# Where ScalarE and GpSimd round one rotated projection at layer 1's first head

## The chip, the cores and the metric

The kernel is one program on one core of a Trainium2 chip. What counts is its device time in microseconds (us). All times below come from runs and from one profiled execution of the kernel before the change. Engine names are those of the profile: PE is TensorE (PEld its weight loads), DVE is VectorE, ACT is ScalarE, POOL is GpSimd, SP is SyncE.

## What is computed

The model has two pre-norm layers over an input of 8 sequences of 512 tokens and width 128. Layer 0 is attention with relative positions and a mixture of experts; layer 1 is attention with rotated queries and keys (16 heads of width 64, causal) and a small feed-forward part. The change is in layer 1's attention alone:

```python
q = split_heads(x @ Wq)
k = split_heads(x @ Wk)
v = split_heads(x @ Wv)
q = apply_rope(q)
k = apply_rope(k)
sim = jnp.einsum('bid,bjd->bij', q, k) * scale
sim = jnp.where(causal[None], sim, -jnp.inf)
attn = jax.nn.softmax(sim, axis=-1)
out = jnp.einsum('bij,bjd->bid', attn, v)
```

Nothing of this arithmetic changes, only the place of one step in two engines' orders.

## The kernel before, in words

The program is written engine by engine: each engine has its own list of instructions, in an order that the loops write out by hand, and the engines wait for each other through counting semaphores. An engine runs its list strictly in order, so a wait at the head of a list holds all that stands behind it. The outermost loop runs over the 8 sequences `b`. In each, layer 0 comes first, then layer 1's attention; the feed-forward part of layer 1 is woven into the next sequence's layer 0.

Layer 1's attention is a software pipeline whose step is `s_`. At step `s_` head `s_` is normalised, and work for later heads runs ahead of it. There are 16 rotated projections `r`, numbered 0 to 15; even ones are queries and odd ones keys, and each covers two heads. One projection goes through these steps:

- `c_w(r)` on PE (lines 1496 to 1498): three matmuls of halves, 512 columns each.
- `c_turn(r, 0)` and `c_turn(r, 1)` on DVE (lines 1156 and 1159): the products with sine and cosine. SP then swaps neighbouring rows by two DMAs (line 564).
- `c_sum(r)` on POOL (line 758): adds the two products.
- `c_round(r)` on ACT (line 886): the sum rounded to 16 bits, the high half.
- `c_low(r)` on POOL (line 762): sum less high half, the low half. It waits for `c_round(r)`.

`c_score(h)` on PE (line 1533) multiplies high and low halves. At step `s_` PE calls `c_score(s_ + 2)`, which computes row blocks 2 and 3 of head `s_ + 2` and blocks 1 and 0 of the head after it, alternately. At step 1, `c_score(3)` therefore touches head 4 for the first time and waits for the high and low halves of projections 4 and 5 before its first matmul. Each block also waits until DVE has emptied its bank for the head before (`c_min`).

Then, per head:

- `c_min(h, i)` on DVE (line 1169): adds the mask, takes the row's minimum, and copies the scores out of PSUM into `prob`. Four calls, on 128, 256, 384 and 512 columns.
- `c_exp(h, i)` on ACT (line 893): the exponentials with row sums, four calls.
- `c_inverse(h)` on DVE (line 1178): the reciprocal of the row sums.
- `c_scale`: the rows are multiplied by that inverse. ACT takes the 512 columns of block 3 (line 899), DVE the 384 columns of block 2 (line 1183), POOL the 128 and then the 256 columns of blocks 0 and 1 (line 751).
- PE turns the result (`c_transpose`, line 1571), ACT (line 907) and DVE (line 1191) copy it out, and PE multiplies it with the values.

At step 0 the three orders that matter read, in this kernel: ACT scales head 0, rounds projection 5, and exponentiates head 1. POOL scales head 0 in two instructions, makes the low half of projection 5, and sums projection 6. DVE takes the inverse of head 0, `c_min(2, 2)`, `c_min(2, 3)`, `c_turn(7, 0)`, scales head 0, `c_min(3, 0)`, `c_min(3, 1)`, `c_turn(7, 1)`.

Of the kernel before, what the change touches and what calls it, by code (L numbers as in the profile page):

```python
# [37 lines left out]
CH = 16  # L38
# [140 lines left out]
def score_order(h, i):  # L179

    return (4 * h + 1, 4 * h - (h > 0), 4 * h + 2, 4 * h + 3 + (h < CH - 1))[i]
# [36 lines left out]
def build(nc, ins, out):  # L218
    ctx = ExitStack()
    with ctx:  # L220
# [101 lines left out]
        def after(b, name, k):  # L322

            return sem[name], MADE[name] * b + k + 1
# [54 lines left out]
        def first_rstd(pool, b, k_):  # L379
            pool.wait_ge(*after(b, "f_aggr", 4 * k_ + 3))  # L380
            pool.tensor_scalar(vare[:], mv[:, :, 1], EPS, None, ALU.add).then_inc(sem["f_rstd"], 1)
            pool.wait_ge(*after(b, "f_rstd", 2 * k_))
            pool.tensor_tensor(rstd[:], vare[:], half[:], ALU.pow).then_inc(sem["f_rstd"], 1)
# [322 lines left out]
        with nc.Block(no_gpsimd_drain=True) as block:  # L706
# [30 lines left out]
            @block.gpsimd  # L737
            def _(pool):
                def rstd_of(layer):

                    pool.wait_ge(*after(b, "ln_aggr", 4 * layer + 3))
                    pool.tensor_scalar(vare[:], mv[:, :, 1], EPS, None, ALU.add).then_inc(sem["ln_rstd"], 1)  # L742
                    pool.wait_ge(*after(b, "ln_rstd", 2 * layer))
                    pool.tensor_tensor(rstd[:], vare[:], half[:], ALU.pow).then_inc(sem["ln_rstd"], 1)

                def c_scale(h, i):

                    if i == 0:
                        pool.wait_ge(*after(b, "c_inv_dve", h))
                    p_ = prob[:, h % 4, ROWS[i]:ROWS[i] + (i + 1) * P]  # L750
                    pool.tensor_scalar(p_, p_, inv[:, h % 4, i:i + 1], None, ALU.mult).then_inc(sem["c_scale_pool"], 1)  # L751

                def c_sum(r):
                    pool.wait_ge(*after(b, "c_turn_dve", 2 * r + 1))
                    pool.wait_ge(swapped[r % 2], 32 * (CH // 2 * b + r // 2 + 1))
                    if r >= 2:
                        pool.wait_ge(*after(b, "c_lo_pool", r - 2))
                    pool.tensor_tensor(a32[:, r % 2, :], ta[:, r % 2, 1, :], twin[:, r % 2, :], ALU.add).then_inc(sem["c_sum_pool"], 1)  # L758

                def c_low(r):  # L760
                    pool.wait_ge(*after(b, "c_hi_act", r))
                    pool.tensor_tensor(clo[:, r % 6, :], a32[:, r % 2, :], chi[:, r % 6, :],  # L762
                                       ALU.subtract).then_inc(sem["c_lo_pool"], 1)

                for b in range(B):
                    if b + 1 < B:
                        first_rstd(pool, b, 0)
                        first_rstd(pool, b, 1)
                    rstd_of(0)
                    for e in range(E):  # L770
                        if e == 4 and b:
                            routed_rstd(pool, b - 1)
                        for c in (1, 3):
                            w = 4 * e + c
                            pool.wait_ge(*after(b, "m_relu_act", 2 * w + 1))
                            if e >= 2:
                                pool.wait_ge(*after(b, "m_down_pe", e - 2))
                            pool.tensor_tensor(ml[:, w % 8, :], mr[:, w % 4, :], mh[:, w % 8, :], ALU.subtract  # L778
                                               ).then_inc(sem["m_lo_pool"], 1)
                    rstd_of(1)  # L780

                    for s_ in range(-6, CH):
                        r, h = s_ + 6, s_
                        if h >= 0:
                            c_scale(h, 0)
                            c_scale(h, 1)
                        if 0 <= r - 1 < CH:
                            c_low(r - 1)
                        if r < CH:
                            c_sum(r)  # L790
                routed_rstd(pool, B - 1)

            @block.scalar
            def _(act):
# [87 lines left out]
                def c_round(r):  # L882
                    act.wait_ge(*after(b, "c_sum_pool", r))
                    if r >= 6:
                        act.wait_ge(*after(b, "c_s_pe", score_order(2 * ((r - 6) // 2) + 1, 3)))
                    act.activation(chi[:, r % 6, :], a32[:, r % 2, :], ACT.Copy).then_inc(sem["c_hi_act"], 1)

                def c_exp(h, i):
                    act.wait_ge(*after(b, "c_min_dve", 4 * h + i))
                    if h >= 4 and i == 0:  # L890
                        act.wait_ge(*after(b, "c_inv_dve", h - 4))
                    p_ = prob[:, h % 4, ROWS[i]:ROWS[i] + (i + 1) * P]
                    act.activation(p_, p_, ACT.Exp, bias=mn[:, h % 4, i:i + 1], scale=-1.0,  # L893
                                   accum_out=total[:, h % 4, i:i + 1]).then_inc(sem["c_exp_act"], 1)
# [20 lines left out]
                for b in range(B):  # L915
# [74 lines left out]
                    for s_ in range(-6, CH + 4):  # L990
                        r, e = s_ + 6, s_ + 1
                        if s_ >= 14 and s_ - 1 < CH:
                            c_turned(s_ - 1)
                        if 0 <= s_ < CH:
                            c_scale(s_)
                        if 0 <= r - 1 < CH:
                            c_round(r - 1)
                        if -5 < s_ <= -1:
                            c_v(2 * s_ + 8)
                        if 2 * r < RAMP:  # L1000
                            fill("r%d" % (2 * r))
                            fill("r%d" % (2 * r + 1))
                        if s_ >= 5 and s_ % 2:
                            c_context((s_ - 5) // 2)
                        if 0 <= s_ - 1 < 13:
                            c_turned(s_ - 1)
                        if 0 <= e < CH:
                            for i in range(NB):
                                c_exp(e, i)
                        if b + 1 < B and s_ == 15:  # L1010
                            for h, i in ((0, 0), (0, 1), (0, 2), (0, 3), (1, 0), (1, 1)):
                                a_exp(b + 1, h, i)
                        if b + 1 < B and s_ == 17:
                            a_step(b + 1, 1)
                        if b + 1 < B and s_ == 19:
                            a_step(b + 1, 2)
# [852 lines left out]
```

## Time and profile before

| what | value |
|---|---|
| time, median of 3 runs | 2572.98 us (2570.5 to 2574.82) |
| time of the profiled execution | 2570.61 us |
| its span, first to last instruction | 2569.0 us |
| PE busy | 2160.6 us, 84% |
| DVE busy | 1775.4 us, 69% |
| ACT busy | 1743.8 us, 68% |
| POOL busy | 730.0 us, 28% |
| mean granted TensorE clock | 0.947 |

The profiled execution took 1.6 us more than its span. It lies at the low end of the three runs, 2.4 us under their median. Busy shares are means over stages with different limits; around the change all four engines take turns in waiting.

### The profile page before, as it was taken

The page shows a single profiled execution, that of the slowest core. Times are in us where ns is not written, and L with a number is a line of the kernel's source. Part 1 is how long each engine was busy: PE and PEld are TensorE (multiplying, and loading weights), DVE is VectorE, ACT ScalarE, POOL GpSimd, SP SyncE. Part 2 cuts the span into 40 slices and gives each one's busy share as a digit, 9 for nine tenths or more (in the row PEclk, how much of TensorE's full clock was granted, in tenths as well). Part 3 has the DMA queues.
Part 4 walks back from the last instruction along what each step waited for, and adds up shares of the span by engine and source line. Part 5 has one row for each costly group of instructions (what it writes and reads, how often), then busy time and mean ns, then how long its engine had stood idle before and what let it go on. Part 6 is the DMA issues. An engine that isn't in the chain of part 4 may idle for free.

```text
span 2569.0 us, 44770 instructions
## 1 busy us (share of the span) xinstructions
PE 2160.6 (84%) x15656; PEld 1294.9 (50%) x15656; DVE 1775.4 (69%) x4849; ACT 1743.8 (68%) x3533; POOL 730.0 (28%) x731
## 2 busy tenths in 40 slices
PE   3678879889888889889798898888888888987887
PEld 1235635456454555446455564545644464554644
DVE  3466676856967678766777668685697767864593
ACT  3366657866777667777577676786677766874764
POOL 3000254003720146003450036301371024600472
PEclk8589989999999999999998999999999999989998
DMA  4763332533243442433316323353414344151010
GB/s 164 327 218 154 142 133 95 188 144 153 98 145 128 185 175 72 168 148 144 148 59 217 160 119 123 113 169 164 164 72 168 134 170 160 67 191 39 16 56 5
DMA packets 121808, 352.92 MB, mean 137 GB/s; under 512 B 11112, under 2 KB 21488, under 8 KB 104944
## 3 DMA queue, kind: packets, MB, share of 16 engines
q1 hardware_dynamic: 121584, 350.06, 36.4%
q8 instruction: 125, 2.05, 0.3%
q14 instruction: 99, 0.81, 0.1%
HBM read 146.07 MB, written 169.87 MB: 123 GB/s over the span
## 4 chain that ended last, share of the span: by engine, by line
PE 49%; ACT 19%; DVE 15%; issue 9%; POOL 1%; DMA 1%; SPq 0%; DVEq 0%; ACTq 0%; POOLq 0%
PE ps L1411 6%; PE ps L1585 5%; PE ps L1496 4%; PE ps L1424 4%; PE ps L1498 4%; PE ps L1497 4%; PE ps L1533 3%; ACT v L821 3%; DVE ps L1057 3%; ACT pt L893 3%; PE ps L1571 2%; PE ps L482 2%; DVE pt L1169 2%; PE ps L1596 2%; DVE ext L1191 2%
## 5 line engine op out<-in xcount | busy, mean ns | idle before, releaser
L821 ACT ACTIVATE v<-ps,mx 128x512 f32<-128x512 f32 x416 | 277.4, 690 | 90.4 <-DVE mx L1057 89.0
L1411 PE MATMUL ps<-k_ident,v 128*128 128x128 f32 x1664 | 245.8, 294 | 40.4 <-ACT v L821 15.3
L893 ACT ACTIVATE pt<-pt,mn 128x128 f32<-128x128 f32 (+3 forms) x512 | 279.7, 551 | 0.0
L778 POOL TENSOR_TENSOR pt<-pt 128x512 f16<-128x512 f32 x128 | 149.9, 1173 | 439.8 <-ACT pt L974 439.8
L1411 PEld LDWEIGHTS ps<-k_ident,v 128*128 128x128 f32 x1664 | 194.9, 149 | 151.5 <-ACT v L821 56.6
L751 POOL TENSOR_SCALAR pt<-pt,inv 128x128 f32<-128x128 f32 (+1 forms) x256 | 198.3, 786 | 227.4 <-DVE inv L1178 227.4
L1057 DVE CUSTOM_DVE_ANT_0 ps<-ps,work 128x512 f32<-128x512 f32 x352 | 235.1, 713 | 31.9 <-PE ps L1397 31.9
L1169 DVE CUSTOM_DVE_ANT_0 pt<-ps,k_mask_s 128x128 f32<-128x128 f32 (+3 forms) x512 | 231.3, 481 | 31.8 <-PE ps L1533 28.8
L1571 PE MATMUL ps<-k_ident,pt 128*128 128x128 f32 x1280 | 210.9, 295 | 23.2 <-DVE ext L1191 16.2
L527 PE MATMUL ps<-pz,qv 128*128 128x128 f16 (+2 forms) x768 | 187.3, 272 | 50.7 <-ACT ext L542 16.3
L971 ACT ACTIVATE pt<-ps,k_m_b 128x512 f16<-128x512 f32 x256 | 176.8, 691 | 62.3 <-PE ps L1498 62.3
L532 PE MATMUL ps<-pz,qv 128*128 128x128 f16 (+2 forms) x768 | 187.9, 271 | 32.3 <-DVE v L550 11.1
L1533 PE MATMUL ps<-pt 64*128 64x512 f16 (+3 forms) x1536 | 189.0, 307 | 30.3 <-POOL pt L762 26.3
L1571 PEld LDWEIGHTS ps<-k_ident,pt 128*128 128x128 f32 x1280 | 152.7, 148 | 119.8 <-issue 72.2
L1191 DVE COPY ext<-ps 128x384 f32<-128x384 f32 (+2 forms) x384 | 148.8, 414 | 88.3 <-PE ps L1571 88.0
L1585 PE MATMUL ps<-ext,v 128*64 128x512 f32 (+3 forms) x1024 | 176.6, 467 | 38.5 <-ACT work L913 37.8
L758 POOL TENSOR_TENSOR work<-work 128x512 f32<-128x512 f32 x128 | 169.9, 1327 | 91.7 <-DMA work<-work 55.7
L829 ACT ACTIVATE pt<-ps 128x512 f32<-128x512 f32 x272 | 151.2, 600 | 46.1 <-PE ps L1411 46.0
L742 POOL TENSOR_SCALAR vare<-mv 128x4 f32<-128x4 f32 x16 | 3.6, 228 | 621.5 <-DVE mv L1031 621.5
L1131 DVE TENSOR_TENSOR pt<-pt 128x512 f16<-128x512 f32 x128 | 89.0, 696 | 131.8 <-ACT pt L974 131.8
L974 ACT ACTIVATE pt<-ps,k_m_b 128x512 f32<-128x512 f32 x256 | 177.7, 694 | 0.0
L1496 PE MATMUL ps<-s_m_w,pt 128*128 128x128 f16 x1024 | 174.8, 219 | 2.0 <-issue 1.0
(214 smaller groups left out, 5306.1 us busy)
## 6 DMA issues: line engine op xcount, KB each, us to landing
work<-spill SPq DMA_DIRECT2D x88, 1024.0 KB, 5.1
spill<-ext SPq DMA_DIRECT2D x64, 1280.0 KB, 4.7
spill<-v SPq DMA_DIRECT2D x32, 1280.0 KB, 4.8
spill<-work SPq DMA_DIRECT2D x32, 1280.0 KB, 4.6
ext<-spill SPq DMA_DIRECT2D x40, 1024.0 KB, 5.0
work<-work SPq DMA_DIRECT2D x256, 128.0 KB, 2.0
pt<-in_m_w SPq DMA_DIRECT2D x2, 2048.0 KB, 12.0
xin<-in_x SPq DMA_DIRECT2D x8, 256.0 KB, 2.8
```

The costliest lines, as they stand in the source:

```text
L532: last = pe.matmul(dst[:, lo - w * S:hi - w * S], qv[:, g, i * P + 1:(i + 1) * P + 1], pz[:, h, m:m + hi - lo], start=True, stop=True)
L751: pool.tensor_scalar(p_, p_, inv[:, h % 4, i:i + 1], None, ALU.mult).then_inc(sem["c_scale_pool"], 1)
L821: act.activation(score_rows(h)[:, i, :], bank((i + 2) % 4), ACT.Exp, bias=mx[:, h % 2, i, 0:1], scale=-1.0).then_inc(sem["a_exp_act"], 1)
L893: act.activation(p_, p_, ACT.Exp, bias=mn[:, h % 4, i:i + 1], scale=-1.0, accum_out=total[:, h % 4, i:i + 1]).then_inc(sem["c_exp_act"], 1)
L1057: dve.tensor_tensor_reduce(bank((i + 2) % 4), bank((i + 2) % 4), shifted[h % HELD][:, i, :], -A_SCALE, FAR, ALU.add, ALU.min, mx[:, h % 2, ...
L1169: dve.tensor_tensor_reduce(prob[:, h % 4, ROWS[i]:ROWS[i] + w], ps[:, at, c0:c0 + w], k["mask_s"][:, (NB - 1 - i) * P:(NB - 1 - i) * P + w ...
L1191: dve.tensor_copy(probt[:, h % 4, COLS[j]:COLS[j] + S - j * P], bank(bank_of(h, j))[:, 0:S - j * P]).then_inc(sem["c_pt_dve"], 1)
L1411: last = pe.transpose(bank(4 + j % 2)[:, blk(i)], score_rows(h)[:, i, blk(j)], ident[:])
L1496: pe.matmul(dst, a[0], b_[0], start=begin, stop=True, skip_group_check=True)
L1533: last = pe.matmul(ps[:, at, c0:c0 + w], a[rows, q, blk(i)], b_[rows, kk, 0:w], start=t == 0, stop=True, skip_group_check=True)
L1571: last = pe.transpose(bank(bank_of(h, j))[:, blk(i - j)], prob[:, h % 4, ROWS[i] + j * P:ROWS[i] + (j + 1) * P], ident[:])
L1585: last = pe.matmul(bank(6)[CDH * (h % 2):CDH * (h % 2) + CDH, j * P:S], v[:, j, CDH * h:CDH * (h + 1)], probt[:, h % 4, COLS[j]:COLS[j] + ...
```

## The change

At step 0 of each sequence, and there alone, projection 5's two halves move ahead of head 0's scaling. On ACT `c_round(5)` is now issued right behind the fourth exponential of head 0, at the end of step -1, where before it stood behind ACT's share of the scaling. On POOL `c_low(5)` stands ahead of the two scaling instructions, where before it stood behind them. `c_sum(6)` stays behind all three. No instruction is added or taken away, and no wait is changed; PE, DVE and SP keep their lists.

```diff
--- before.py
+++ after.py
@@ -781,10 +781,12 @@
 
                     for s_ in range(-6, CH):
                         r, h = s_ + 6, s_
+                        if h == 0:
+                            c_low(r - 1)
                         if h >= 0:
                             c_scale(h, 0)
                             c_scale(h, 1)
-                        if 0 <= r - 1 < CH:
+                        if h and 0 <= r - 1 < CH:
                             c_low(r - 1)
                         if r < CH:
                             c_sum(r)
@@ -993,7 +995,7 @@
                             c_turned(s_ - 1)
                         if 0 <= s_ < CH:
                             c_scale(s_)
-                        if 0 <= r - 1 < CH:
+                        if s_ and 0 <= r - 1 < CH:
                             c_round(r - 1)
                         if -5 < s_ <= -1:
                             c_v(2 * s_ + 8)
@@ -1007,6 +1009,8 @@
                         if 0 <= e < CH:
                             for i in range(NB):
                                 c_exp(e, i)
+                                if e == 0 and i == 3:
+                                    c_round(r)
                         if b + 1 < B and s_ == 15:
                             for h, i in ((0, 0), (0, 1), (0, 2), (0, 3), (1, 0), (1, 1)):
                                 a_exp(b + 1, h, i)
```

ACT's list at head 0 of the first sequence, before. L893 are the exponentials, L899 the scaling, L886 the rounding.

```order
L893 ACTIVATE pt,total<-pt,mn 128x512
L899 ACTIVATE pt<-pt,inv 128x512
L886 ACTIVATE pt<-work 128x512
L893 ACTIVATE pt,total<-pt,mn 128x128
L893 ACTIVATE pt,total<-pt,mn 128x256
```

The same place of ACT's list after the change; all its line numbers have grown by 2.

```order
L895 ACTIVATE pt,total<-pt,mn 128x512
L888 ACTIVATE pt<-work 128x512
L901 ACTIVATE pt<-pt,inv 128x512
L895 ACTIVATE pt,total<-pt,mn 128x128
L895 ACTIVATE pt,total<-pt,mn 128x256
```

The rounding and the scaling have changed places; the exponentials of head 0 before them and of head 1 behind them stand as they did.

POOL's list at the same head, before. L758 are sums (of projections 5 and 6), L751 the two scalings, L762 the low half of projection 5.

```order
L758 TENSOR_TENSOR work<-work 128x512
L751 TENSOR_SCALAR pt<-pt,inv 128x128
L751 TENSOR_SCALAR pt<-pt,inv 128x256
L762 TENSOR_TENSOR pt<-work,pt 128x512
L758 TENSOR_TENSOR work<-work 128x512
```

POOL's list there after the change, with the same line numbers.

```order
L758 TENSOR_TENSOR work<-work 128x512
L762 TENSOR_TENSOR pt<-work,pt 128x512
L751 TENSOR_SCALAR pt<-pt,inv 128x128
L751 TENSOR_SCALAR pt<-pt,inv 128x256
L758 TENSOR_TENSOR work<-work 128x512
```

The low half now stands between the sum of projection 5 and the scalings, and the sum of projection 6 follows the scalings directly.

## Rows read from the trace of the kernel before

**Rows 1.** The page: the chain that ended last by engine, and line 1533's group
```profile
PE 49%; ACT 19%; DVE 15%; issue 9%; POOL 1%; DMA 1%; SPq 0%; DVEq 0%; ACTq 0%; POOLq 0%
...
L1533 PE MATMUL ps<-pt 64*128 64x512 f16 (+3 forms) x1536 | 189.0, 307 | 30.3 <-POOL pt L762 26.3
```

**Rows 2.** Timeline, first sequence: start us, length us, engine, line, [idle before <-releaser]
```profile
351.61 1.28 POOL L758 TENSOR_TENSOR work<-work 128x512 f32<-128x512 f32 x1
...
353.93 0.38 PE L1498 MATMUL ps<-qhi,s_c_wk 128*128 128x512 f16 x1
...
354.19 0.19 ACT L893 ACTIVATION_READ_ACCUMULATOR pt<-pt,mn 128x1 f32 x1
354.42 0.18 DVE L1178 RECIPROCAL inv<-total 128x4 f32<-128x4 f32 x1 [0.86 <-ACT pt L893]
...
354.63 0.72 ACT L899 ACTIVATE pt<-pt,inv 128x512 f32<-128x512 f32 x1 [0.25 <-DVE inv L1178]
354.70 1.52 POOL L751 TENSOR_SCALAR pt<-pt,inv 128x128 f32<-128x128 f32 x2 [1.82 <-DVE inv L1178]
...
355.26 0.61 ACT L886 ACTIVATE pt<-work 128x512 f16<-128x512 f32 x1
...
356.18 1.38 DVE L1183 TENSOR_SCALAR pt<-pt,inv 128x384 f32<-128x384 f32 x1
356.19 1.16 POOL L762 TENSOR_TENSOR pt<-work,pt 128x512 f16<-128x512 f32 x1
...
357.30 1.40 POOL L758 TENSOR_TENSOR work<-work 128x512 f32<-128x512 f32 x1
...
357.44 0.48 PE L1533 MATMUL ps<-pt 64*128 64x384 f16 x1 [3.13 <-POOL pt L762]
...
358.17 2.10 PE L1533 MATMUL ps<-pt 64*128 64x256 f16 x11 [0.25 <-DVE mn L1169]
```

**Rows 3.** The chain in order of time, same place: start us, us, what
```profile
356.26 1.30 DVE pt L1183
...
358.17 2.10 PE ps L1533 x9
```

**Rows 4.** Groups of POOL, shapes apart: busy us, mean ns | idle before
```profile
L751 POOL TENSOR_SCALAR pt<-pt,inv 128x128 f32<-128x128 f32 x128 | 80.9, 632 | 227.4 <-DVE inv L1178 227.4
```

**Rows 5.** Timeline, first sequence, POOL and DVE at head 9's scaling
```profile
403.28 1.60 POOL L751 TENSOR_SCALAR pt<-pt,inv 128x128 f32<-128x128 f32 x2 [1.29 <-DVE inv L1178]
...
404.22 0.42 DVE L1183 TENSOR_SCALAR pt<-pt,inv 128x384 f32<-128x384 f32 x1
```

**Rows 6.** Timeline, first sequence, one step later (head 1's scaling)
```profile
361.48 1.27 POOL L758 TENSOR_TENSOR work<-work 128x512 f32<-128x512 f32 x1
...
362.31 0.66 DVE L1183 TENSOR_SCALAR pt<-pt,inv 128x384 f32<-128x384 f32 x1
...
363.19 0.56 DVE L1191 COPY ext<-ps 128x384 f32<-128x384 f32 x1 [0.23 <-PE ps L1571]
```

**Rows 7.** Timeline, second sequence, the same step
```profile
664.75 1.15 POOL L762 TENSOR_TENSOR pt<-work,pt 128x512 f16<-128x512 f32 x1
...
665.79 1.55 DVE L1183 TENSOR_SCALAR pt<-pt,inv 128x384 f32<-128x384 f32 x1
665.86 1.26 POOL L758 TENSOR_TENSOR work<-work 128x512 f32<-128x512 f32 x1
...
666.04 0.60 ACT L907 ACTIVATE ext<-ps 128x512 f32<-128x512 f32 x1 [1.58 <-PE ps L1571]
```

**Rows 8.** Windows, 12 us from head 0's inverse, sequences 0 and 2; PEclk after POOL
```profile
354.42:366.42 12.00, 8.52 (x43) 4.48 (x44) 10.13 (x31) 8.28 (x23) 8.63 (x10) 0.72 0.15 52
...
959.60:971.60 12.00, 7.99 (x46) 4.45 (x47) 10.74 (x33) 8.62 (x24) 8.96 (x10) 0.86 0.18 66
```

**Rows 9.** Timeline, inverse of head 15 (sequence 0); of heads 0, 15 (sequence 2)
```profile
430.71 0.18 DVE L1178 RECIPROCAL inv<-total 128x4 f32<-128x4 f32 x1 [1.29 <-ACT pt L893]
...
959.60 0.18 DVE L1178 RECIPROCAL inv<-total 128x4 f32<-128x4 f32 x1 [0.81 <-ACT pt L893]
...
1034.33 0.18 DVE L1178 RECIPROCAL inv<-total 128x4 f32<-128x4 f32 x1 [1.30 <-ACT pt L893]
```

## The prediction

> **What bounds the kernel now.** I read the page first. PE carries half of the chain that ended last, but ACT and DVE together carry a third [rows 1], so one place read closely says more than the shares. Among the page's groups one stands out for this change: PE sat idle for 26.3 us before score matmuls, waiting for POOL's line 762, the low half that is moved [rows 1]. There are 8 sequences, so that is close to 3.3 us in each. I then read the timeline at that place in the first sequence. PE ends the last projection matmul at 354.31 and starts `c_score(3)` only at 357.44, after an idle 3.13 us that POOL's low half of projection 5 ended [rows 2]. In between POOL does its two scalings (354.70 to 356.22) and only then the low half (356.19 to 357.35) [rows 2].
>
> That looks like a gain of one POOL step, but the next row of PE is the one to read. After one matmul PE waits again, for DVE's line 1169, and goes on at 358.17 [rows 2]. That is the block of head 4, which needs `c_min(3, 1)`. The chain in order of time agrees: it does not go through POOL there. It goes through DVE's scaling of head 0, 1.30 us of it, then DVE's minima, and enters PE at 358.17 [rows 3]. **So the wait that ends last is DVE's, and the change helps only as far as it makes DVE's scaling end earlier.**
>
> Why does that scaling take 1.38 us, for 384 columns that take 0.42 us elsewhere [rows 2, 5]? DVE comes to it when the turn before it ends, at 356.26 (the chain's row starts there [rows 3]). POOL's low half started at 356.19 and ended at 357.35, and DVE's scaling ended at 357.56, 0.21 us behind it [rows 2]. DVE was shut out for as long as POOL's instruction ran, and got in ahead of POOL's next one, although that one was already started (357.30) [rows 2]. That one, a sum, took 1.40 us against 1.27 for another sum [rows 2, 6]: POOL in turn was held by about 0.13 us.
>
> **The change part by part.** Nothing is added or removed; two steps change places in each of 8 sequences.
>
> *ACT.* The rounding needs the sum of projection 5, which ended at 352.89 [rows 2], so it starts at once behind the last exponential, whose accumulator read starts at 354.19 [rows 2]; say at 354.3. It takes 0.61 us [rows 2] and ends near 354.9. ACT waits for the inverse until 354.63 anyway, so its scaling slips only from 354.63 to about 354.8, and all behind it comes about 0.4 us earlier: 0.25 of idle time is filled and the order is otherwise the same. Nobody waits for ACT's scaling before PE's transposes, which stand behind the scores that run until 360.27 [rows 2]. Cost nothing; if that cover were gone, 0.17 us a sequence.
>
> *POOL.* The low half starts near 355.0 and ends near 356.15, in place of 357.35: 1.2 us earlier. The two scalings run from 356.1 to about 357.6, in place of 354.70 to 356.22, so 1.4 us later. PE's first transpose, which needs them, stands behind scores that run until 360.27 [rows 2]; 2.7 us of cover hide it, and 1.4 us is what it would cost without. The sum of projection 6 starts about 0.35 us later, 357.65 in place of 357.30. It ends near 358.95 in place of 358.70 (357.30 and 1.40 [rows 2]). Its first user is ACT's rounding a step later, and POOL's scaling of head 1 stands behind it. Nothing, unless POOL becomes the bound (a rival below). SP's swaps and their DMAs follow DVE's turns and keep their places.
>
> *DVE.* It arrives at 356.26 as before, since nothing ahead of it changes. What holds it now is POOL's first scaling, 128 columns, 0.63 us in the mean [rows 4]: 356.1 to about 356.7. From the row of 357.56 DVE gets in 0.21 us behind that end, so the scaling ends near 356.92 in place of 357.56. **Gain 0.64 us.** The bounds: not held at all it takes 0.42 us [rows 5] and ends at 356.60, a gain of 0.96; held through both scalings it ends near 357.85, a loss of 0.3. I take the middle because the nearest row shows DVE let in between two POOL instructions.
>
> *PE.* The low half is there at 356.2, and PE runs one matmul, then waits for `c_min(3, 1)` until 357.53. 8 x 0.64 = 5.1 us at this place.
>
> *What is left a step later.* DVE meets POOL again at head 1's scaling. The sequences come in two kinds, four of each. In the first kind (sequence 0) DVE's scaling starts at 362.31 (the turn before it ends 0.08 later, as at 356.18 and 356.26), in the middle of a POOL sum that began at 361.48, and ends at 362.97; DVE then even waits 0.23 us for PE [rows 6]. POOL's sum stays where it is, at about 361.5, so DVE arriving 0.64 earlier (361.75 for 362.39) is still just behind its start and is held to its end, near 363.0. The copy behind it starts at 362.92 in place of 363.19: 0.27 us of the 0.64 are left. In the second kind (sequence 1) DVE arrives at 665.87, 0.02 us behind the start of that sum, and loses 1.55 us [rows 7]. Arriving at 665.23 it falls into the low half, which ends at 665.90, and so goes in at 665.9 and ends 1.2 us earlier. There ACT's copy and its four exponentials, which PE's first transposes release at 666.04 [rows 7], become the later ones. They gain PE's 0.64, DVE gains 1.2; between the two I take 0.8, near the smaller, since the later one decides. Together 4 x 0.27 + 4 x 0.8 = 4.3 us.
>
> *The clock.* The long stop of PE has an aftermath: in every sequence the granted clock falls to 0.50 (1.2 GHz of 2.4) within 12 us of head 0's inverse. Over those 12 us it is 0.72 in four sequences (6.7 us at 0.50, from 0.28 x 12 / 0.5) and 0.86 in the other four (3.4 us) [rows 8]. From head 0's inverse to head 15's the first sequence takes 76.29 us and the third 74.73 [rows 2, 9], so the longer low stretch goes with up to 1.56 us. PE's stop shrinks from 3.86 to 3.2 us, by a sixth. If of eight sequences one goes from the long to the short kind, that is 1.5 us; none gives 0, two give 3. I take 1.5.
>
> Sum: 4.3 + 1.5 = 5.8 us, so the profiled execution would go from 2570.61 to 2564.8 us. The runs' median stands 2.4 us above that execution; taken from it, the prediction is 2567.2 us. A difference of 0.2% (5.1 us) is about what a measurement can tell from no change here.
>
> **The rivals.**
>
> *B. POOL's scaling does not hold DVE.* At head 9 DVE's scaling runs in its 0.42 us in the middle of POOL's pair, which takes 1.60 us there against 1.52 [rows 2, 5]. So DVE got in while POOL's second scaling was under way. If the first one lets it in too, the gain at PE is 0.96 us, DVE comes to head 1's scaling at 361.43, ahead of the sum, in all sequences, and 0.9 is left each time: 7.2, with 2 for the clock 9.2 us, 2563.8 us. For it: that row. Against it: at head 9 DVE came 0.4 us after the start of a 256-column scaling, here it comes 0.15 after that of a 128-column one. The Trainium skill, "SBUF — State Buffer", section "Who interferes with whom", speaks for the forecast and against B: whoever of DVE in a two-port mode and GpSimd issues first keeps the shared pair for the whole instruction. By that rule B could not be. The rows of lines 762 and 758 agree with it (1.38 and 1.55 us), the row at head 9 does not.
>
> *C. DVE is held through both scalings.* POOL's two start without a gap (1.52 us for both [rows 2]); if the second takes the place before DVE does, DVE's scaling ends near 357.85, 0.3 us later than now. The stop of PE grows by 0.3 in each sequence: 8 x 0.3 = 2.4 us, 2575.4 us, and with one or two more long stretches of low clock up to 2578. It decides at the hand-over from one POOL instruction to the next. Against it: the row in which DVE finished 0.21 behind POOL's low half with a POOL sum already started [rows 2].
>
> *D. The gain is given back within the stage.* POOL has 4.1 us of work a step (1.52, 1.16 and 1.40 [rows 2]) and is done with its sum no earlier than now; wherever DVE meets one of POOL's long instructions again, a gain of 0.3 to 0.8 can be swallowed by a hold of 1.2 to 1.3 us. Then 0 to 2 us are left, 2571 to 2573 us. For it: the first kind of sequence, which gives back 0.37 at the first meeting. Against it: the steps that follow repeat the same order relative to each other, so a shift of all is carried.
>
> **How the numbers follow.** Forecast 0.42, B 0.22, D 0.23, C 0.13. The forecast's own range, 2564 to 2570, takes the clock's term from 0 to 3 and 1.5 for the runs' spread. To hold 8 in 10 the range reaches down to 2561.5 (B, without its lower tail) and up to 2574.5 (D, and the lower part of C). Faster by over 0.2% is below 2567.8: half of the forecast's cases or a little more (0.23) and nearly all of B (0.21), 0.44. Slower by over 0.2%, above 2578.1, is only C's tail: 0.04. Same: 0.52.
>
> **What would show it.** In the changed profile at head 0: POOL's low half ends near 356.15 after the same start; PE's idle time by line 762 falls from 26.3 us to near 16 (8 x 1.2 less); PE's second row names DVE and comes near 357.5. DVE's scaling there takes 0.74 us (forecast), 0.42 (B) or 1.6 to 1.7 (C). From head 0's inverse to head 2's the first kind gains 0.27, the second 0.8. I am wrong if DVE's scaling stays near 1.38, or if the time from head 0's inverse to head 15's stays at 74.7 to 76.3 while the first step is shorter (D).

## The result, and the profile after

The changed kernel is faster, and by about twice what was predicted. Over 20 runs its median is 2559.15 us (2550.67 to 2572.28), against 2571.24 us (2567.7 to 2578.11) over 20 runs of the kernel before. The ratio is 0.9947, with a 95% interval of 0.9937 to 0.9957: 12 us less, where 5.8 were forecast. The median lies 8.0 us under the predicted 2567.2 us and 2.4 us under the range, which began at 2561.5. Of the 8.0 us 6.3 are of the gain; the other 1.7 are of the starting point, since the prediction counted from the median of three runs, 2572.98 us.

One profiled execution of the changed kernel took 2564.59 us, with a span of 2563.0. It is the second slowest of the 20, so its span must not be set against the old one as a measure of the change; what happens around head 0 can be.

The page's two lines that answer to [rows 1], of the kernel after:

```profile
PE 49%; ACT 18%; DVE 14%; issue 9%; POOL 1%; DMA 1%; SPq 0%; ACTq 0%; DVEq 0%; POOLq 0%
...
L1537 PE MATMUL ps<-pt 64*128 64x512 f16 (+3 forms) x1536 | 185.5, 303 | 22.9 <-POOL pt L762 16.1
```

PE's idle time behind line 762 went from 26.3 to 16.1 us, as 8 x 1.2 us would have it. That is 10 us, but it is not the gain: PE waits longer for DVE right behind it. The timeline of the first sequence, which answers to [rows 2] (line numbers behind the edits have grown by 2 to 4):

```profile
355.48 0.19 ACT L895 ACTIVATION_READ_ACCUMULATOR pt<-pt,mn 128x1 f32 x1
355.57 0.61 ACT L888 ACTIVATE pt<-work 128x512 f16<-128x512 f32 x1
355.70 0.18 DVE L1182 RECIPROCAL inv<-total 128x4 f32<-128x4 f32 x1 [0.86 <-ACT pt L895]
...
356.09 0.71 ACT L901 ACTIVATE pt<-pt,inv 128x512 f32<-128x512 f32 x1
...
356.26 1.16 POOL L762 TENSOR_TENSOR pt<-work,pt 128x512 f16<-128x512 f32 x1 [2.10 <-DMA work<-work]
...
357.40 1.63 POOL L751 TENSOR_SCALAR pt<-pt,inv 128x128 f32<-128x128 f32 x2
357.46 0.52 DVE L1187 TENSOR_SCALAR pt<-pt,inv 128x384 f32<-128x384 f32 x1
...
357.52 0.32 PE L1537 MATMUL ps<-pt 64*128 64x384 f16 x1 [1.92 <-POOL pt L762]
...
358.59 1.15 PE L1537 MATMUL ps<-pt 64*128 64x256 f16 x11 [0.75 <-DVE mn L1173]
359.00 1.27 POOL L758 TENSOR_TENSOR work<-work 128x512 f32<-128x512 f32 x1
359.06 0.16 DVE L1182 RECIPROCAL inv<-total 128x4 f32<-128x4 f32 x1
```

Counted from head 0's inverse, PE's second start came 3.75 us behind it before (354.42 to 358.17) and 2.89 now (355.70 to 358.59): 0.86 us earlier. DVE's scaling takes 0.52 us in place of 1.38, which is the same 0.86. The chain in order of time, which answers to [rows 3], still runs through DVE there, with less of it:

```profile
357.55 0.44 DVE pt L1187
...
358.59 1.15 PE ps L1537 x9
```

The best measure of the change is the stage's own length. In all runs below the reciprocals were read from the timeline in all 8 sequences; "step 1" is the time from head 0's to head 1's, "step 2" from head 1's to head 2's, and so on, and the stage goes from head 0's to head 15's. The changed kernel was also profiled a second time (the first run of the next section).

| mean of 8 sequences, us | before | after | after, again |
|---|---|---|---|
| step 1 | 4.22 | 3.38 | 3.36 |
| step 2 | 6.56 | 5.79 | 6.17 |
| step 3 | 5.18 | 5.21 | 5.20 |
| step 4 | 5.66 | 5.36 | 5.78 |
| steps 5 to 15 | 53.76 | 53.78 | 53.78 |
| stage | 75.38 | 73.53 | 74.29 |

Steps 5 to 15 did not change by more than 0.02 us. The stage lost 1.85 and 1.09 us a sequence, 14.8 and 8.7 us over 8, about the 12 us between the medians. All else in the two programs is the same, yet outside these stages the three executions took 1965.9, 1974.8 and 1966.1 us: the first profiled execution of the changed kernel lost 9 us there. Its granted clock stood at 0.50 for 266 us outside the stages, against 221 and 210 in the other two.

### The profile page after: what moved, and what is told of

Same layout as the page of the kernel before. It is cut to its first block, busy times and chain, and to the rows that moved or that the text cites. A ratio compares the mean times of both kernels' runs of the same rounds, so it can differ in the third digit from the quotient of the medians.

```text
span 2563.0 us, 44770 instructions
## 1 busy us (share of the span) xinstructions
PE 2166.4 (85%) x15656; PEld 1301.8 (51%) x15656; DVE 1767.3 (69%) x4849; ACT 1745.7 (68%) x3533; POOL 732.1 (29%) x731
## 4 chain that ended last, share of the span: by engine, by line
PE 49%; ACT 18%; DVE 14%; issue 9%; POOL 1%; DMA 1%; SPq 0%; ACTq 0%; DVEq 0%; POOLq 0%
PE ps L1415 7%; PE ps L1589 4%; PE ps L1428 4%; PE ps L1500 4%; PE ps L1502 4%; PE ps L1501 4%; ACT v L823 3%; PE ps L1537 3%; DVE ps L1061 3%; ACT pt L895 3%; PE ps L1575 2%; PE ps L482 2%; DVE pt L1173 2%; PE ps L1600 2%; DVE ext L1195 2%
## 5 line engine op out<-in xcount | busy, mean ns | idle before, releaser
L1415 PE MATMUL ps<-k_ident,v 128*128 128x128 f32 x1664 | 251.2, 298 | 40.5 <-ACT v L823 15.6
L751 POOL TENSOR_SCALAR pt<-pt,inv 128x128 f32<-128x128 f32 (+1 forms) x256 | 199.8, 792 | 194.8 <-DVE inv L1182 194.8
L1537 PE MATMUL ps<-pt 64*128 64x512 f16 (+3 forms) x1536 | 185.5, 303 | 22.9 <-POOL pt L762 16.1
L758 POOL TENSOR_TENSOR work<-work 128x512 f32<-128x512 f32 x128 | 170.0, 1328 | 94.8 <-DMA work<-work 79.1
L1401 PE MATMUL ps<-ks,qu 32*128 32x512 f16 x512 | 126.1, 407 | 59.8 <-ACT v L823 33.7
```

Of the source, the lines that this page charges most:

```text
L1415: last = pe.transpose(bank(4 + j % 2)[:, blk(i)], score_rows(h)[:, i, blk(j)], ident[:])
L1537: last = pe.matmul(ps[:, at, c0:c0 + w], a[rows, q, blk(i)], b_[rows, kk, 0:w], start=t == 0, stop=True, skip_group_check=True)
```

## The experiments

Each run was timed beside the kernel before on the same chip; ratios are to that kernel.

**The changed kernel again.** No edit.

> The changed kernel once more, for a second profile of it. Theory 1 (what I now hold): from head 0's inverse to head 1's the time falls by 0.86 us in every sequence, because DVE's scaling gets in between or beside POOL's two scalings; from head 1's to head 2's it falls by 0 to 2 us, depending on where the low stretch of the clock lies, 0.8 in the mean; the time from head 0's inverse to head 15's is 73 to 74 us in the mean of 8 sequences against 75.4 before; total 10 to 13 us less than before. Rival (the rest of the program has changed too): the stage's gain is the same but the total differs from it by more than the 5 us that two executions differ by.

2558.73 us against 2572.17, ratio 0.9957 (0.9942 to 0.9972). That is 13.4 us less, just above the 10 to 13 expected. Step 1 is 3.36 us in all 8 sequences. The stage is 74.29 us, 0.3 above what was expected of it. The gain is of the stage. Inside it the two executions differ by 0.8 us a sequence, in steps 2 and 4; the runs below in which PE's stop is filled show that step 2 goes by the clock.

**POOL's half alone.**

```diff
                         r, h = s_ + 6, s_
+                        if h == 0:
+                            c_low(r - 1)
                         if h >= 0:
                             c_scale(h, 0)
                             c_scale(h, 1)
-                        if 0 <= r - 1 < CH:
+                        if h and 0 <= r - 1 < CH:
                             c_low(r - 1)
```

> POOL's half of the change alone: the low half of projection 5 ahead of POOL's scalings, ACT's rounding left behind ACT's scaling. The low half then waits for the rounding that ends near 355.87 in the first sequence's clock, runs 355.95 to 357.1, and both scalings of POOL come behind it. Theory 1 (DVE's hold by POOL's low half ends last): DVE is held until 357.1 in place of 357.35, its scaling ends 0.24 us earlier, so 0.24 us a sequence at head 1's inverse, and POOL's scaling of head 1 comes 1 us later, which may cost it again; total -4 to +3 us. Rival (PE's wait for the low half is what counts): PE's first score matmul comes 0.25 us earlier and the gain is the same 0.24 a sequence. The two differ only in DVE's scaling: about 1.1 us long by theory 1.

2569.73 us, ratio 0.9994 (0.9981 to 1.0007): no difference that the total can tell. Step 1 is 3.98 us in all sequences, 0.24 less than 4.22 to the hundredth, and DVE's scaling takes 1.14 us, as expected. PE's wait (2.89 us) is also 0.24 shorter, so this run does not tell the two theories apart by itself. The timeline of this kernel, first sequence:

```profile
355.47 1.16 POOL L762 TENSOR_TENSOR pt<-work,pt 128x512 f16<-128x512 f32 x1 [3.07 <-ACT pt L888]
...
356.60 1.62 POOL L751 TENSOR_SCALAR pt<-pt,inv 128x128 f32<-128x128 f32 x2
...
356.72 0.47 PE L1535 MATMUL ps<-pt 64*128 64x384 f16 x1 [2.89 <-POOL pt L762]
```

POOL now stands idle for 3.07 us for the rounding. Its half is worth little without ACT's.

**ACT's half alone.** POOL's hunk of the change is left out, ACT's kept:

```diff
-                        if 0 <= r - 1 < CH:
+                        if s_ and 0 <= r - 1 < CH:
                             c_round(r - 1)
...
                                 c_exp(e, i)
+                                if e == 0 and i == 3:
+                                    c_round(r)
```

> ACT's half of the change alone: the rounding ahead of ACT's scaling, POOL's order as before. POOL does its scalings first, so its low half stays where it was. Theory 1: DVE's scaling stays at 1.38 us, head 0's inverse to head 1's stays at 4.22 us, total within 3 us of before. Rival (ACT's filled idle time is worth something by itself, 0.35 us a sequence): the time from head 0's inverse to head 1's falls to about 3.9 and the total by 3 us.

2571.61 us, ratio 1.0003 (0.9989 to 1.0017). Step 1 is 4.22 us, as before. The timeline of this kernel, first sequence, shows the rounding early and all the rest where it was:

```profile
354.61 0.62 ACT L886 ACTIVATE pt<-work 128x512 f16<-128x512 f32 x1
354.74 0.18 DVE L1180 RECIPROCAL inv<-total 128x4 f32<-128x4 f32 x1 [0.86 <-ACT pt L893]
...
356.50 1.38 DVE L1185 TENSOR_SCALAR pt<-pt,inv 128x384 f32<-128x384 f32 x1
356.51 1.15 POOL L762 TENSOR_TENSOR pt<-work,pt 128x512 f16<-128x512 f32 x1
```

So ACT's idle time was free, and ACT's half alone moves nothing (0.6 us less in the median). POOL's alone takes its 0.24 us from step 1 and 2.4 us from the median, where the interval of the ratio still holds 1. Together they take 12.

**DVE's scaling late, in the kernel before.** This run tells which wait ended last: the low half comes as late as before, but the minimum is taken from behind the held scaling.

```diff
-                        if 0 <= s_ < CH:
+                        if 0 < s_ < CH:
                             c_scale(s_)
                         if 0 <= t < CH:
                             c_turned(t, 1)
                         if 0 <= h + 1 < CH:
                             c_min(h + 1, 0)
                             c_min(h + 1, 1)
+                        if s_ == 0:
+                            c_scale(s_)
```

> The kernel before with another change, in DVE's list alone: at step 0 DVE scales head 0 behind its minima for head 3, blocks 0 and 1, in place of ahead of them. ACT and POOL keep the order of before, so the low half comes as late as before (357.35). Theory 1: the minimum that PE waits for is no longer behind the held scaling, so PE goes on at 357.5 in place of 358.17, 0.7 us earlier, though the low half is no earlier; the held scaling is 0.5 to 0.8 us long, head 0's inverse to head 1's falls from 4.22 to about 3.7, total 3 to 9 us less. Rival (PE's wait for the low half is what counts): nothing is gained, total within 2 us of before, and PE's second wait merely vanishes into the first.

2562.35 us, ratio 0.9966 (0.9951 to 0.9981), 9.8 us less where 3 to 9 were expected. The rival falls. The timeline, first sequence:

```profile
356.04 0.18 DVE L1178 RECIPROCAL inv<-total 128x4 f32<-128x4 f32 x1 [0.86 <-ACT pt L893]
...
357.81 1.16 POOL L762 TENSOR_TENSOR pt<-work,pt 128x512 f16<-128x512 f32 x1
358.01 0.42 DVE L1169 CUSTOM_DVE_ANT_0 pt<-ps,k_mask_s 128x256 f32<-128x256 f32 x1
...
358.35 0.83 DVE L1183 TENSOR_SCALAR pt<-pt,inv 128x384 f32<-128x384 f32 x1
...
359.07 2.39 PE L1535 MATMUL ps<-pt 64*128 64x384 f16 x12 [3.13 <-POOL pt L762]
```

PE still waits 3.13 us for the low half, exactly as before, and the kernel is faster all the same: all 12 score matmuls now run in one go from 3.03 us behind the inverse, where 11 of them began at 3.75. Step 1 is 3.67 us. The hold is still there, but DVE meets it 0.54 us after POOL's low half has started, so its scaling takes 0.83 us in place of 1.38.

**Both edits together.** The same DVE edit on top of the changed kernel.

> The changed kernel with DVE's order of the earlier run on top: low half and rounding early, and DVE's scaling of head 0 behind the minima for head 3. Theory 1 (PE's stop ends by the later of the low half and the minimum): the minimum now comes 0.4 to 0.5 us earlier than in the changed kernel, DVE's work stays the same, so head 0's inverse to head 1's stays near 3.36 us; PE's stop is 0.45 us shorter, head 1's inverse to head 2's falls a little below the changed kernel's 5.8 to 6.2; total 0 to 4 us less than the changed kernel. Rival (the two edits remove the same wait and nothing else is there): total within 2 us of the changed kernel and the low stretches of the clock as often as there.

2554.74 us, ratio 0.9928 (0.9905 to 0.9951); its interval and the changed kernel's overlap. Step 1 is 3.51 us, not the 3.36 expected: DVE's scaling takes 0.68 us now. It meets POOL's second scaling, and the row shows that this one does hold it a little:

```profile
355.02 1.16 POOL L762 TENSOR_TENSOR pt<-work,pt 128x512 f16<-128x512 f32 x1 [2.10 <-DMA work<-work]
...
356.16 1.53 POOL L751 TENSOR_SCALAR pt<-pt,inv 128x128 f32<-128x128 f32 x2
...
356.77 0.68 DVE L1187 TENSOR_SCALAR pt<-pt,inv 128x384 f32<-128x384 f32 x1
...
356.90 2.10 PE L1539 MATMUL ps<-pt 64*128 64x256 f16 x11 [0.30 <-DVE mn L1173]
```

Step 2 is 5.55 us in the mean and the stage 73.16. In one of the 8 sequences the clock did not fall, and there steps 2 and 3 took 4.32 and 4.29 us, a stage of 71.08.

**PE kept busy in the stop, on the kernel before (12 matmuls) and after (7).** The added lines stand at the head of step 1 in PE's loop; their product is not used.

```diff
+                        if s_ == 1:
+                            emptied(7)
+                            for _ in range(12):
+                                pe.matmul(bank(7), split["c_wq"][:, 0, blk(0)], xh, start=True, stop=True)
                         if -1 <= s_ + 2 < CH:
                             c_score(s_ + 2)
```

> The kernel before, with twelve matmuls of 512 columns added on PE at step 1 of each sequence, ahead of the scores that wait; their product goes to a free PSUM bank and is not used. They last 2.6 us by the 0.22 us apart of such matmuls at full clock and fill most of the 3.1 us stop. Theory 1 (part of the gain is the clock, which falls after the stop): the granted clock stays at 1.00 in the 12 us behind head 0's inverse in nearly all sequences; head 0's inverse to head 1's stays at 4.22 us (DVE's hold is untouched), head 1's to head 2's falls from 6.56 to about 5.3 us in the mean, head 3's to head 4's to 5.2; total 8 to 14 us less. Rival (the clock has no share, DVE's hold is all): head 1's to head 2's stays above 6.2 us, total within 3 us of before, or longer by the added matmuls.

> The changed kernel with seven such matmuls (1.5 us) at the same place, ahead of the scores. Theory 1: both parts add. Head 0's inverse to head 1's 3.36 us, head 1's to head 2's 4.7 us in nearly all sequences (as in the two of the changed kernel's first profile without a low stretch), 72.3 us for the stage, total 8 to 16 us less than the changed kernel and 20 to 28 less than before. Rival (the low stretch costs nothing once DVE is not held): total within 3 us of the changed kernel.

On the kernel before: 2559.78 us, ratio 0.9942 (0.992 to 0.9963). That is 14.8 us less, where 8 to 14 were expected. On the changed kernel: 2541.94 us, ratio 0.9872 (0.9852 to 0.9892), 33 us less than the kernel before, where 20 to 28 were expected. Work that serves nothing makes both kernels faster. The windows of the kernel before with it (columns as in [rows 8]; sequences 0 and 3, both of which had the long low stretch before), then its PE rows:

```profile
357.82:369.82 12.00, 9.56 (x61) 4.86 (x59) 11.86 (x34) 9.85 (x27) 10.30 (x11) 1.00 0.15 52
1263.68:1275.68 12.00, 9.62 (x61) 4.91 (x59) 11.86 (x34) 9.85 (x27) 10.31 (x11) 1.00 0.13 49
```

```profile
357.55 2.75 PE L1731 MATMUL ps<-qhi,s_c_wq 128*128 128x512 f16 x12
359.58 1.38 DVE L1183 TENSOR_SCALAR pt<-pt,inv 128x384 f32<-128x384 f32 x1
359.59 1.16 POOL L762 TENSOR_TENSOR pt<-work,pt 128x512 f16<-128x512 f32 x1
...
360.85 0.32 PE L1533 MATMUL ps<-pt 64*128 64x384 f16 x1 [0.54 <-issue]
...
361.57 1.15 PE L1533 MATMUL ps<-pt 64*128 64x256 f16 x11 [0.41 <-DVE mn L1169]
```

In the 12 us behind head 0's inverse the granted clock stays at 1.00, which is 2.4 GHz, in all 8 sequences of both kernels. DVE's hold is untouched at 1.38 us, step 1 stays at 4.22, and PE's 11 matmuls, which took 2.10 us in [rows 2], take 1.15. With no low stretch there, the first three steps no longer scatter:

| us, clock at 1.00, each the same in all 8 sequences to 0.01 | before + 12 matmuls | after + 7 matmuls |
|---|---|---|
| step 1 | 4.22 | 3.36 |
| step 2 | 5.17 | 4.71 |
| step 3 | 5.17 | 5.28 |
| sum of the three | 14.56 | 13.35 |

So with the clock held, the change is worth 1.21 us a sequence, 9.7 us in all. Step 4 scatters from 5.17 to 6.41 in both and is not counted: in four of the 8 sequences of each kernel the clock falls after all, 12.1 to 14.4 us behind head 0's inverse, and there alone step 4 is longer than 5.18. The added matmuls keep the clock up through steps 2 and 3, and beyond them in half of the sequences only. Of the run with 7 matmuls more is gained than its stage explains: the stage went from 75.38 to 72.84 us, 20 us over 8 sequences, and the total fell by 33. Its profiled execution also took 9 us less than the kernel before outside the stages, 1956.7 us. Whether that is the edit's doing was not tried.

**The change at every head.**

```diff
-                        if h == 0:
+                        if 0 <= r - 1 < CH:
                             c_low(r - 1)
                         if h >= 0:
                             c_scale(h, 0)
                             c_scale(h, 1)
-                        if h and 0 <= r - 1 < CH:
-                            c_low(r - 1)
...
-                        if s_ and 0 <= r - 1 < CH:
+                        if s_ < 0 and 0 <= r - 1 < CH:
                             c_round(r - 1)
...
-                                if e == 0 and i == 3:
+                                if i == 3 and r < CH:
                                     c_round(r)
```

> The change made at every head in place of the first alone: POOL makes the low half ahead of its two scalings at all steps, and ACT rounds behind the fourth exponential of the step before. Theory 1 (DVE's scaling is held by POOL's low half and not by its scalings): at heads 2 to 5 and 7, where DVE's scaling takes 1.30 to 1.36 us before and after the change, it falls to 0.4 to 0.6 us; if DVE is what those steps go by, each gets 0.5 to 0.9 us shorter than its 5.17 us, 20 to 36 us over 8 sequences. Rival (there the low half and ACT's work end last, or POOL's later scalings hold PE's transposes): DVE's scaling gets shorter but the steps stay at 5.17 us or get longer.

2545.67 us, ratio 0.9892 (0.9871 to 0.9914). Steps 3 to 5 fall from 5.18 us to between 4.29 and 4.73 (the mean of step 3 is 4.43), the stage to 71.44. Not every step gains: steps 7 and 9 grow from 5.26 and 5.25 us to 5.70 and 5.69, so steps 5 to 15 together are only 0.8 us shorter. DVE's scaling does not fall to 0.4 or 0.6 in all of them, as expected, but to 0.4 to 0.9. The timeline of this kernel, sixth sequence, head 3:

```profile
1876.53 1.16 POOL L762 TENSOR_TENSOR pt<-work,pt 128x512 f16<-128x512 f32 x1 [0.74 <-ACT pt L886]
...
1877.00 0.91 DVE L1185 TENSOR_SCALAR pt<-pt,inv 128x384 f32<-128x384 f32 x1
...
1877.67 1.61 POOL L751 TENSOR_SCALAR pt<-pt,inv 128x128 f32<-128x128 f32 x2
```

DVE comes in the middle of the low half and is done 0.22 us behind its end (1877.69), so its scaling takes 0.91 us, where 1.38 is what it takes when both start together.

**Combinations.** To see whether the gains add, and for the fastest kernel: the DVE edit and 7 matmuls on the changed kernel; 7 matmuls on the kernel with the change at every head; the DVE edit at head 0 on top of that; and the DVE edit at all heads in its place (`if 0 <= s_ < CH: c_scale(s_)` behind the two minima).

> Low half and rounding early, DVE's scaling of head 0 late, and the seven added matmuls at step 1. Theory 1: without the low stretch every sequence runs as the one of the earlier run without it, 3.51, 4.32 and 4.29 us for the first three steps, 71.1 us for the stage against 72.8 with DVE's order left; total 8 to 14 us less than the changed kernel with the added matmuls. Rival (the 4.32 and 4.29 us were chance): the first three steps take together what they take without DVE's edit, 13.3 us, and the totals agree within 3 us.

> The change at all heads and the seven added matmuls at step 1. Theory 1 (the two gains are of different steps and add): head 0's inverse to head 1's 3.36 us, head 1's to head 2's 5.4 us or less in all sequences, later steps as in the run with all heads (4.4 to 5.1 us); total 5 to 15 us less than that run. Rival (at head 1 the low half is what ends last there and swallows it): head 1's to head 2's stays at 6 us, total within 3 us of that run.

> The same with DVE's scaling of head 0 behind the minima. Theory 1: the first step 3.5 us, the second 0.4 to 0.9 us shorter than without this edit; total 2 to 8 us less. Rival: no difference beyond 2 us, because with the stop filled PE gives the pace and the minimum is early enough.

> The same with DVE's scaling behind the minima at all heads. With the low half early at all heads DVE still spends 0.9 us in that scaling at heads 2 to 5, since it arrives in the middle of the low half. Theory 1: arriving 0.6 us later it meets POOL's scalings and takes 0.4 to 0.5 us, so steps 3 to 6 get up to 0.4 us shorter, up to 12 us in all. Rival (PE's transposes wait for that scaling, and the copies behind them for PE): the steps get longer by the 0.6 us that it comes later, and the total grows by 10 us or more.

| kernel | median, us | ratio (95%) | steps 1, 2, 3 | stage |
|---|---|---|---|---|
| change, DVE edit, 7 matmuls | 2543.5 | 0.9889 (0.9862 to 0.9916) | 3.52, 4.33, 4.29 | 71.10 |
| every head, 7 matmuls | 2540.91 | 0.9882 (0.9858 to 0.9906) | 3.36, 5.39, 4.73 | 71.20 |
| every head, DVE edit at head 0, 7 matmuls | 2536.02 | 0.9857 (0.9835 to 0.9879) | 3.47, 5.25, 5.26 | 71.36 |
| every head, DVE edit at all, 7 matmuls | 2534.91 | 0.9862 (0.9828 to 0.9895) | 3.46, 5.04, 4.84 | 71.67 |

The first came out as theory 1 had it: 3.52, 4.33 and 4.29 us in all 8 sequences, so the one sequence of the earlier run was no chance. Its total, though, is no lower than that of the changed kernel with the matmuls alone, where 8 to 14 us less were expected. The stage did lose its 14 us over 8 sequences (72.84 to 71.10), but outside the stages this profiled execution took 1971.7 us and that one 1956.7. In the second the steps came as expected, but the stage is only 0.24 us shorter than without the matmuls: what the clock gives at step 2 is taken at steps 3 and 4, which then run at 4.73 us in all sequences. The DVE edit at head 0 gave nothing in the stage, and there the clock fell all the same in four of the 8 sequences, 7.6 to 8.0 us behind head 0's inverse, where step 3 takes 5.8 us and not 4.72. At all heads neither theory held: DVE's scaling did fall at heads 2 to 5, to 0.43 to 0.70 us in the mean, but it takes 1.28 at head 7, and the steps did not get shorter. The gains do not add: all four stages end at 71.1 to 71.7 us, where the change at every head alone has 71.4. The totals differ by more than the stages do, but their intervals overlap, and nothing here ranks the four. Any of them beats both kernels, by 29 to 38 us against before.

## Why the prediction was wrong

**What held.** DVE's scaling of head 0, held by POOL, was what ended PE's stop, not the low half: the run with DVE's order alone shows it, with PE's wait for POOL unchanged at 3.13 us. ACT's rounding cost nothing and its idle time was free. POOL's scalings came 1.4 us later and held nobody: in the first sequence they end 3.33 us behind the inverse and PE's first transpose starts at 4.75. The low half came 1.2 us earlier and PE's idle time behind it fell to 16.1 us where "near 16" stood.

**The first step that failed: "What holds it now is POOL's first scaling".** I took 0.64 us, with the middle of three values, because "the nearest row shows DVE let in between two POOL instructions". Rival B was right in kind and nearly in size: DVE arrived at 357.55, 0.15 us behind the start of POOL's first scaling (357.40), and was done at 357.99. It took 0.52 us against 0.42 unhindered, and POOL's pair took 1.63 against 1.52. The row at head 9 had shown this and I had given it 0.22. The gain is 0.86 us at step 1 in seven of the 8 sequences and 0.75 in the other. The Trainium skill, "SBUF — State Buffer", section "Who interferes with whom", says that whoever issues first keeps the shared pair for its whole instruction. The two-input instructions agree (where DVE's scaling comes during line 762, in the rows above, it is done 0.21 to 0.22 us behind that line's end); POOL's scaling, the one-input instruction, does not, by the starts and lengths that the profile gives, and the measurement decides. I had leaned on that rule against the row.

**The second: "POOL's sum stays where it is ... and is held to its end".** By it, four sequences kept 0.27 us of their 0.64, and with the 0.8 taken for the other four 5.1 us became 4.3. With DVE 0.86 us early in place of 0.64, and the sum itself 0.08 later behind the inverse, DVE just gets in ahead of the sum. The timeline of the changed kernel, fourth sequence, which kept the long low stretch and answers to [rows 6]:

```profile
1265.58 1.16 POOL L762 TENSOR_TENSOR pt<-work,pt 128x512 f16<-128x512 f32 x1
1266.59 0.41 DVE L1187 TENSOR_SCALAR pt<-pt,inv 128x384 f32<-128x384 f32 x1
1266.70 1.43 POOL L758 TENSOR_TENSOR work<-work 128x512 f32<-128x512 f32 x1
```

Step 2 is 6.72 us there, as in the same kind before, so all of the 0.86 is kept. At full clock DVE comes earlier still and meets the pair of scalings, which answers to [rows 7]; second sequence:

```profile
660.18 1.54 POOL L751 TENSOR_SCALAR pt<-pt,inv 128x128 f32<-128x128 f32 x2
...
661.06 0.41 DVE L1187 TENSOR_SCALAR pt<-pt,inv 128x384 f32<-128x384 f32 x1
661.69 1.16 POOL L762 TENSOR_TENSOR pt<-work,pt 128x512 f16<-128x512 f32 x1
```

The 0.8 us of the second kind stood on one sequence of four. DVE's scaling of head 1 takes 1.55, 1.13, 1.23 and 0.73 us in those four before, yet step 2 takes 6.39 to 6.40 in all: that hold did not set the step.

In place of the 4.3 us of these two terms the runs with the clock held show 9.7. That is most of the miss: 5.4 of 6.3 us. Set kind against kind without the added matmuls, they come to less. To head 2's inverse a sequence with the long low stretch took 10.94 us before and takes 10.08 after, one with the short stretch 10.62 before and 9.46 to 9.69 after (once 8.65). That is 4 x 0.86 and 4 x about 1.1, near 7.8 us. Both ways the two terms were too small by 3.5 us or more; how the rest is split between DVE and the clock depends on the way of counting.

**The third: the clock, "I take 1.5".** The direction was right, but the price and the kinds were not. The 1.56 us between the first and the third sequence was put down to the long low stretch. Most of it is of step 4, 6.40 us against 5.18, where the first sequence has a second low stretch that the 12 us windows of [rows 8] don't reach. The next 12 us of the same two sequences before:

```profile
366.42:378.42 12.00, 10.47 (x63) 5.50 (x62) 11.13 (x33) 8.34 (x23) 8.25 (x9) 0.86 0.12 44
971.60:983.60 12.00, 10.29 (x71) 5.27 (x69) 12.00 (x33) 9.55 (x29) 9.59 (x11) 1.00 0.12 46
```

The long stretch in place of the short one costs 0.32 us at step 2 (6.72 against 6.40). What gained was a kind that was left out: sequences without any low stretch. Windows of the changed kernel, sequences 0, 1 and 3:

```profile
355.70:367.70 12.00, 8.32 (x49) 4.80 (x49) 11.48 (x35) 10.43 (x29) 11.02 (x12) 0.86 0.17 60
655.62:667.62 12.00, 7.27 (x50) 4.07 (x50) 11.79 (x38) 11.11 (x31) 11.44 (x12) 1.00 0.19 68
1259.56:1271.56 12.00, 9.29 (x47) 4.94 (x47) 9.88 (x34) 9.11 (x25) 9.65 (x11) 0.72 0.15 54
```

Before, four sequences had the long stretch at 0.50, four the short one, none neither. The long one stood where the clock fell inside PE's stop, 1.9 to 3.5 us behind the inverse, and the short one where it fell at 3.9 to 4.7, behind the stop's end at 3.75. After, it is one, five and two in one execution, and three, four and one in the other. Step 2 takes 6.72 us with the long stretch, 6.1 to 6.3 with the short one as a rule and 4.71 without. So the clock's share in the 12 us is what the 9.7, or the 7.8, leave, 2 to 4 us, but the stages differ by 6 us in all between two executions of the same kernel.

**The other rivals.** C, the one slower than before, did not happen: no run shows DVE held through both scalings. D, the gain given back within the stage, did not either, since steps 5 to 15 agree to 0.02 us. It did come true for the combinations. B came nearest, with 9.2 us. Its 7.2 us for DVE are near the 7.8 of kind against kind, and it too had no kind without a low stretch, where step 2 gets another half microsecond shorter (5.17 to 4.71). The range, which cut off B's lower tail, missed the median by 2.4 us.

What stays open: where the 9 us outside the stages went in the run with 7 matmuls, which has 219 us at 0.50 there against 221 before, and why the stages of all these variants settle at 71.1 to 71.7 us.

## What to carry to other kernels

When an engine waits twice in a row, read the second wait: the one that ends last is the only one worth removing, and here it went through DVE, which POOL was holding. What a moved instruction then runs beside matters as much as when it ends, so look in the trace for every pair of instructions that would meet anew, and let that row count for more than a general rule. And a stop of TensorE can have a price after its end; here matmuls that serve nothing paid for themselves in it. Before pricing such a stretch from two sequences, check step by step that they differ in nothing else.

## What the runs showed of the hardware

- A DVE scaling of 384 fp32 columns, SBUF to SBUF, takes 0.42 us alone. Where it meets one of POOL's two-input instructions of 512 columns it is done only after that one's end: it takes 1.38 us where it comes at a low half's start, 1.55 just behind a sum's start [rows 7], 0.83 and 0.91 where it comes 0.5 us into a low half. Beside POOL's one-input scalings it takes 0.41 to 0.68 us, and their pair 1.53 to 1.63 us in place of 1.50 to 1.52. It also gets in where POOL's next instruction, a sum, has just started, which then takes 1.40 to 1.43 us in place of 1.27.
- With a PE stop of 3.9 us the granted clock fell to 0.50 within 12 us of head 0's inverse in 8 of 8 sequences of the kernel before, during the stop or up to 1 us behind its end. With 2.75 us of that stop filled it stayed at 1.00 through those 12 us in 8 of 8, and fell 13.5 to 14.4 us behind the inverse in four. Twelve unused matmuls a sequence made the kernel 15 us faster (0.9942, 0.992 to 0.9963).
- Outside the changed stages the same instructions took 1956.7 to 1978.6 us in the profiled executions. The stretch from one sequence's last inverse to the next one's first, without the last such stretch, took from 223.9 us, with 3 us at 0.50, to 231.3, with 20. That scatter is as large as the change, and a stage's own length shows what the total hides.
